# A factorization machine's scores: the loads of V moved from SyncE's queue into GpSimd's, in line with x

### What does this kernel compute?

```python
# r_x: (1024, 50000) int32, V: (50000, 64) f32, bias: (50000, 1) f32, g_bias: scalar
xf = x.astype(V.dtype)
xv = xf @ V
sum_sq = jnp.sum(xv * xv, axis=-1)
sq_sum = xf @ jnp.sum(V * V, axis=-1)
second_order = 0.5 * (sum_sq - sq_sum)
linear = g_bias + xf @ bias
return linear + second_order[:, None]
```

### What was edited?

V's loads are issued by GpSimd instead of SyncE. Load t, with the V of chunks 2t + 2 and 2t + 3, comes right behind the issue of chunk 2t of x, in the same queue; the splits that read it come after the checks of chunks 2t and 2t + 1. The wait for the buffer is the same as before, but GpSimd now makes it between the issues of chunks 2t and 2t + 1. `v_first` stays with SyncE.

```diff
         @block.sync
         def _(sp):
             sp.dma_start(v_first[:, :], v_start[:, :]).then_inc(v_first_landed, 16)
-            for t in range(V_LOADS):
-                first = AHEAD + t * V_GROUP
-                n = min(V_GROUP, CHUNKS - first) * V_WORDS
-
-                if t >= V_SLOTS:
-                    sp.wait_ge(w_ready, first - V_GROUP)
-                sp.dma_start(v_in[t % V_SLOTS][:, 0:n], v_groups[t, :, 0:n]).then_inc(v_landed[t % V_SLOTS], 16)
-
             sp.wait_ge(y_ready, HALVES)
             sp.dma_start(out[:, :], y_sb[:, :]).then_inc(y_stored, 16)
             sp.wait_ge(flag_ready, 1)
@@
         @block.gpsimd
         def _(pool):
+            def load_v(t):
+
+                first = AHEAD + t * V_GROUP
+                n = min(V_GROUP, CHUNKS - first) * V_WORDS
+
+                if t >= V_SLOTS:
+                    pool.wait_ge(w_ready, first - V_GROUP)
+                pool.dma_start(v_in[t % V_SLOTS][:, 0:n], v_groups[t, :, 0:n]).then_inc(v_landed[t % V_SLOTS], 16)
+
 
             for c in range(CHUNKS):
                 s = c % SLOTS
@@
                 else:
                     pool.dma_start(x_bf[s][:, 0:PART_WORDS], x_main[c, :, 0:PART_WORDS]).then_inc(x_landed[s], 16)
                     pool.dma_start(x_bf[s][:, PART_WORDS:], x_main[c, :, PART_WORDS:]).then_inc(last_part_landed, 16)
+                if c % V_GROUP == 0 and c + AHEAD < CHUNKS:
+                    load_v(c // V_GROUP)
             pool.wait_ge(constants_set, CONSTANTS)
```

### What does the profiler show before the change?

How to read it: one execution, slowest core, us unless ns; L and a number is a source line. 1 busy time by engine, 2 the same in 40 slices (tenths; PEclk the granted TensorE clock), 3 DMA queues, 4 the chain that set the end, 5 groups by cost and what they waited for, 6 DMA issues and landing times.

```text
span 513.4 us, 7549 instructions
## 1 busy us (share of the span) xinstructions
PE 333.4 (65%) x3133; PEld 314.6 (61%) x3133; DVE 420.9 (82%) x587; ACT 7.9 (2%) x13; POOL 22.7 (4%) x43
## 2 busy tenths in 40 slices
PE   1258756467664677756578673778757587566697
PEld 0257746467664667655567573667646577566596
DVE  8998878789787888878798787897878798788887
ACT  1000000000000000000000000000000000000004
POOL 1000000000000000000000000000000000030000
PEclk9997878888787888787887797887878878788889
DMA  9999999999999999999999999999999999999995
GB/s 245 231 250 214 223 237 227 232 216 235 225 234 230 215 242 228 229 237 212 252 220 225 236 221 240 214 236 226 234 226 221 239 218 244 218 221 218 214 206 102
DMA packets 7975, 115.49 MB, mean 225 GB/s; under 512 B 1025, under 2 KB 1185, under 8 KB 3745
## 3 DMA queue, kind: packets, MB, share of 16 engines
q0 software_dynamic: 5520, 102.40, 93.1%
q1 hardware_dynamic: 2448, 13.02, 6.5%
HBM read 217.81 MB, written 0.00 MB: 424 GB/s over the span
## 4 chain that ended last, share of the span: by engine, by line
PE 56%; another core or an unknown queue 25%; DMA 17%; issue 1%; DVE 1%; POOL 0%; POOLq 0%
PE acc L448 56%; DMA x_all<-x_main 17%; DVE xv L377 0%; DVE y_sb L385 0%; DVE xv L383 0%; POOL x_all L245 0%; DVE row_wide L407 0%; DVE row_wide L401 0%; DVE wide_count L410 0%; POOLq L553 0%
## 5 line engine op out<-in xcount | busy, mean ns | idle before, releaser
L448 PE MATMUL acc<-w_bf,x_all 128*128 128x198 bf16 x3072 | 326.6, 278 | 166.2 <-DMA x_all<-x_main 166.2
L448 PEld LDWEIGHTS acc<-w_bf,x_all 128*128 128x128 bf16 x3072 | 309.3, 110 | 184.2 <-issue 130.5
L324 DVE TENSOR_TENSOR top_bits<-top_bits,x_all 128x2048 uint16<-128x2048 uint16 x192 | 235.1, 1225 | 83.0 <-DMA x_all<-x_main 77.3
L245 POOL DMA_DIRECT2D x_all<-x_main x31 | 18.3, 593 | 418.0 <-PE acc L448 417.2
L300 DVE TENSOR_REDUCE v_sum<-v_sq 128x12 f32<-128x768 f32 (+1 forms) x33 | 30.9, 935 | 0.0
L307 DVE TENSOR_TENSOR w_bf<-v_rest,w_bf 128x768 bf16<-128x768 f32 x32 | 30.7, 959 | 0.0
L298 DVE TENSOR_TENSOR v_rest<-v_in,w_bf 128x768 f32<-128x768 f32 x30 | 28.5, 951 | 0.0
L296 DVE TENSOR_TENSOR v_sq<-v_in 128x768 f32<-128x768 f32 x30 | 28.5, 950 | 0.0
L302 DVE CAST w_bf<-v_rest 128x768 bf16<-128x768 f32 x32 | 17.7, 553 | 0.0
L295 DVE CAST w_bf<-v_in 128x768 bf16<-128x768 f32 x30 | 16.6, 553 | 0.0
L453 PE MATMUL acc<-zeros 128*128 128x512 bf16 x4 | 1.9, 627 | 10.1 <-DVE x_tail L356 10.1
(11 more groups left out here) (44 smaller groups left out, 27.3 us busy)
## 6 DMA issues: line engine op xcount, KB each, us to landing
x_all<-x_main POOLq DMA_DIRECT2D x31, 3072.0 KB, 51.3
v_in<-v_groups SPq DMA_DIRECT2D x15, 780.0 KB, 20.2
x_all<-x_main POOLq DMA_DIRECT2D x1, 2048.0 KB, 42.4
x_all<-x_main POOLq DMA_DIRECT2D x1, 1024.0 KB, 46.4
v_first<-v_start SPq DMA_DIRECT2D x1, 1007.5 KB, 4.8
x_tail<-x_lead POOLq DMA_DIRECT2D x1, 512.0 KB, 48.4
x_tail<-x_mid POOLq DMA_DIRECT2D x1, 512.0 KB, 50.3
x_tail<-x_mid POOLq DMA_DIRECT2D x2, 256.0 KB, 51.3
```

Source lines behind the costliest of these rows:

```text
L245: pool.dma_start(x_bf[s][:, :], x_main[c, :, :]).then_inc(x_landed[s], 16)
L324: nc.vector.tensor_tensor(top_bits[:, :], top_bits[:, :], x_sub(s % SLOTS, k).bitcast(U16), ALU.max).then_inc(x_checked, 1)
L448: mm = nc.tensor.matmul(block_of(q), x[:, n * P:(n + 1) * P], w, start=False, stop=False, skip_group_check=True)
```

### How fast was the old version?

| what | before |
|---|---|
| time, median of 3 runs (lowest to highest) | 514.95 us (514.5 to 515.3) |
| profiled execution: its own time, span | 515.15 us, 513.4 us |
| busy: VectorE, TensorE matmul, GpSimd, ScalarE | 420.9, 333.4, 22.7, 7.9 us |
| mean granted TensorE clock, of full speed | 0.845 |
| DMA: MB written, mean rate; HBM read | 115.49 MB, 225 GB/s; 217.81 MB |
| queue q0 (GpSimd): packets, MB, share of 16 engines' span | 5520, 102.40, 93.1% |
| queue q1 (SyncE): packets, MB, share of 16 engines' span | 2448, 13.02, 6.5% |
| x chunk load: KB written, median from issue to landing | 3072.0 KB, 51.3 us |
| V load: KB, median from issue to landing | 780.0 KB, 20.2 us |
| TensorE idle ahead of the chunks' matmuls, ended by x's DMA | 166.2 us |
| VectorE idle ahead of the checks, ended by x's DMA | 77.3 us |

### What happened to the run time?

Run time stayed within half a per cent, down by 0.23%.

The kernel after took 513.53 us (median of 10 runs, 513.39 to 514.12), the kernel before 514.66 us in the 10 runs beside them (514.47 to 515.3). The ratio is 0.9977, with a 95% interval of 0.9969 to 0.9985: 1.13 us or 0.23% faster.

The account below looks back on a forecast made before the run. The prediction took the transfers to bound this stretch, with neither possible wait reaching the end. From 514.95 us it took off 0.4 us, half of at most 0.9, for 514.5 us, with a range of 511.0 to 517.5.

Parts of the forecast that it names:

- The transfers bound it, and no byte is removed: Where V loads run among x chunks: DMA share 1.01, PE busy 19.44 of 31 us; 15 loads only move into x's order.
- The gain of 0.4 us: Over 15 V loads: 1.90 us each before, about 1.84 at 434 GB/s; at most 0.9 us to gain, half counted.
- a possible further gain: V packets cutting into x from their own queue might cost x more than same-queue packets; no size given.
- GpSimd's wait holds back the next x issue, and the queue does not run dry: Next x issue held from 266.13 to about 269.3 us; its chunk lands some 48 us later, two more queued ahead.
- V lands before it is wanted: V lands about 1.9 us behind its chunk, wanted after that chunk's six checks, 7.52 us: 5.6 us of slack.
- The way to the slower side: One queue loses the two queues' overlap, 0.3 us in each of 15 pairs: 519.5 us; chance of slower 0.19.

### Why was the prediction right, and where its sum was small?

**The main cause.** A DMA engine that has both V, from SyncE's queue, and x, from GpSimd's, moves a row of one and then a row of the other, and a row of V that comes right behind x takes 251 ns where one behind V takes 238 (which row lies behind x is inferred from the counts). With V in SyncE's queue 1,656 of V's 1,920 rows took 251 ns; in line with x only 240 did, one on each of 16 engines in each of 15 loads. For the transfers, which bound the kernel, a V load of 780 KB thus cost 1.93 us from SyncE's queue and 1.86 us in line. These are thirteen pairs of x chunks with a V load each, 30.95 and 30.88 us a pair, less the 29.02 us of a pair without V. Over 15 loads that is the 1.01 us by which the last of x landed sooner (499.03 against 500.04 us), and nearly all of the measured gain of 1.13 us (513.53 against 514.66 us).

A one-time effect, the moment at which V is loaded and a slower queue are ruled out. With every V load doubled, the distance between the two placements doubled too: 2.10 us at that landing and 2.46 us in the time. Starting SyncE's loads 15 us later changed nothing (514.74 beside 514.58 us). With no x beside them both queues moved V at the same rate (420 and 422 GB/s). What stays open is why a turn costs 13 ns, and whether it costs the same between two other queues, as no run has x and V in any other two.

**"The transfers bound it, and no byte is removed": held.** The DMA share was 1.01 in the middle stretch before and after, and TensorE was idle for a third of both.

**The gain of 0.4 us: too small, and by a step without a row.** The prediction took what a V load cost before, 1.90 us from a single pair, set it against what its bytes would take at x's rate of 434 GB/s, 1.84 us, called 15 times that difference, 0.9 us, the most that could be gained, and counted half of it. Measured was all of it and a little more: 1.01 us at the last landing, 1.13 us in the time. Halving had no row behind it. The price before was better read from thirteen pairs, 1.93 us. That the bytes at x's rate came so near to the price in line, 1.84 against 1.86 us, was in part luck, since the difference comes from turning between queues and not from a rate. The forecast of 514.5 us was 1.0 us over the measured time, 0.3 us of which is the base: it started from 514.95 us, and the kernel before took 514.66 beside the kernel after. A range of 6.5 us about it tests a change of 1 us little, and its likeliest outcome was no change beyond 0.2%, where 0.23% was measured.

**What it named only as a possible further gain was the cause.** It said that V packets cutting into x from their own queue might cost x more, and gave this no size. The runs show the extra cost, but in V's own packets: 13 ns on a row of V behind a row of x, while x's rows took the same within 0.17 us in all. With each V load cut into halves in SyncE's queue, twice as many rows paid it (3,321, at 136 in place of 124 ns), their queue's busy time rose from 33.4 to 36.1 us, x's stayed at 478, and the last of x landed 1.74 us later. Some of that is the price of shorter rows by themselves: two at 124 ns take 10 ns more than one of 238.

The Trainium skill, in the section on queues, rings and completion order of its page "DMA: Bandwidth & Descriptors", states that each DMA engine goes round robin among the queues that have work for it and drains a whole packet before it switches. The traces agree, and here a packet was one row: from 244 to 252 us of the kernel before, x's queue moved 59 packets and V's 60. A V load of 1.9 us of work so took as long as eight rows of x on each engine: it landed 20.2 us after its issue, and 20.0 us when it was issued 15 us later.

**"GpSimd's wait holds back the next x issue, and the queue does not run dry": held.** GpSimd waited for the split and issued V at 236.13 and the next chunk of x at 236.65 us; the chunks landed 49.1 us after their issue, where about 48 was forecast, and the DMA share stayed at 1.01.

**"V lands before it is wanted": held.** VectorE had no wait on V in the kernel after.

**The way to the slower side, that two queues overlap and one would lose it, 519.5 us: did not happen.** The share that it was read from, 1.01 in a stretch with V and 1.00 in one without, was 1.01 with all loads in a single queue too, so it was no sign of two queues at work.

**A trap in the trace.** Against before, the chunks in the middle are checked 1.8 to 2.8 us sooner, and it would be wrong to read that as the gain. V's loads now come one chunk later than they did, so one fewer lies ahead of each chunk, and the last one, behind chunk 28, gives 1.8 us of it back. Chunk 30 is checked, and chunk 31 lands, 1.0 us sooner.

### What carries over to other kernels?

When transfers bound a kernel, a small load from a second queue beside big ones pays for taking turns, here 13 ns on nearly every row, 0.07 us on a load of 1.9 us; placed in line behind the transfer that comes just ahead of its use, it pays for one row on each engine only, provided that its wait does not starve the queue. Price such a change by the difference of long stretches with the same number of loads, and at the last landing, since a load that only moves to another place shifts the landings between. Don't cut loads in a second queue into small pieces: each row of a piece waits for a row of the big transfers (1.83 us here), however short it is, so a load in four pieces can come too late, and it then stops the big transfers as well.

### What did the runs show of the hardware that was not expected?

With each V load cut into four in SyncE's queue the kernel took 645.64 us, 131 us more than with whole loads: VectorE waited 208.3 us for V, in 8 waits of up to 28.3 us, and the queue of x, out of free slots, ran dry. The same cut in the queue of x took 514.64 us. The same bytes, cut in the same way, thus took 131 us more from one queue than from the other. In SyncE's queue each load was then 32 rows of 1,560 bytes for each engine, and each row took its turn with a row of x of 1.83 us, an estimate of about 60 us for the load, where V was wanted after about 40.

GpSimd's queue did not move those short rows one by one. It joined two or three of them in a packet of 3,120 or 4,680 bytes, 2,880 packets in all, where SyncE's queue sent 7,680 of 1,560 bytes.

In line between chunks of x a V load took 1.86 us, a little less than its 0.80 MB at the 421 GB/s measured with V alone, which is 1.90 us. No run here tells why.
